# Moving one more C product of each batch from VectorE to GpSimd in a state-space scan

**Profile.** How to read it: one execution, slowest core, us unless ns; L and a number is a source line. 1 busy time by engine, 2 the same in 40 slices (tenths; PEclk the granted TensorE clock), 3 DMA queues, 4 the chain that set the end, 5 groups by cost and what they waited for, 6 DMA issues and landing times. The chain is left out here.

```text
span 3469.8 us, 60158 instructions
## 1 busy us (share of the span) xinstructions
PE 2919.1 (84%) x21554; PEld 2098.7 (60%) x21563; DVE 2347.0 (68%) x5371; ACT 1664.6 (48%) x3106; POOL 1140.9 (33%) x772
## 2 busy tenths in 40 slices
PE   5888888888779997477589999999889978987997
PEld 3666666666556775244355555555456756876987
DVE  5999999999963444799756666666334435653665
ACT  3666667667642342345324455555434435642332
POOL 2888888888830000000000000000000002234666
PEclk9989999999987998788869999999878988967999
DMA  3212121212110001000110111111011230034553
GB/s 126 98 49 98 49 97 49 97 49 97 49 65 21 16 13 36 18 0 1 36 19 11 21 21 21 21 21 21 6 64 31 52 54 17 1 150 172 187 196 126
DMA packets 59716, 197.31 MB, mean 57 GB/s; under 512 B 12607, under 2 KB 36927, under 8 KB 49511
## 3 DMA queue, kind: packets, MB, share of 16 engines
q1 hardware_dynamic: 54215, 179.91, 16.3%
q0 software_dynamic: 5280, 14.44, 1.1%
HBM read 153.46 MB, written 15.36 MB: 49 GB/s over the span
## 5 line engine op out<-in xcount | busy, mean ns | idle before, releaser
L360 POOL TENSOR_TENSOR mamba_u<-mamba_dtx,mamba_bc 128x1024 f32<-128x1024 f32 x256 | 598.5, 2362 | 144.2 <-PE mamba_ps_y L623 144.1
L446 ACT ACTIVATE mamba_ps_decay<-mamba_dt,mamba_a 128x256 f32<-128x256 f32 x1024 | 426.2, 463 | 218.6 <-DVE mamba_hc L533 153.0
L524 DVE TENSOR_TENSOR_SCAN mamba_ps_decay<-mamba_ps_decay,mamba_u 128x1024 f32<-128x1024 f32 x192 | 439.3, 2288 | 11.1 <-POOL mamba_u L360 11.1
L1778 ACT ACTIVATE self_prob<-self_ps_t 128x1024 f32<-128x1024 f32 x256 | 255.1, 1023 | 199.8 <-DVE self_ps_t L1887 169.5
L2005 PE MATMUL self_ps_s<-self_qk 16*128 16x256 f32 x1968 | 297.3, 422 | 56.4 <-DVE self_top L1876 48.3
L2031 PE MATMUL self_ps_t<-self_qk 20*128 20x256 f32 x2048 | 302.1, 416 | 1.8 <-ACT self_prob L1778 1.8
L1876 DVE CUSTOM_DVE_ANT_0 self_sums<-self_ps_s,self_bias 128x256 f32<-128x256 f32 x492 | 179.3, 421 | 154.6 <-PE self_ps_s L2005 140.8
L1310 DVE TENSOR_REDUCE cross_top<-cross_ps_s 128x8 f32<-128x960 f32 x128 | 148.2, 1158 | 192.7 <-PE cross_ps_s L1441 192.7
L1716 POOL TENSOR_TENSOR self_ao<-self_part 128x512 f32<-128x512 f32 x16 | 20.4, 1277 | 778.2 <-DVE self_part L1904 778.2
L2005 PEld LDWEIGHTS self_ps_s<-self_qk 16*128 16x128 f32 x1968 | 177.9, 195 | 151.9 <-DVE self_top L1876 93.8
L533 DVE TENSOR_TENSOR mamba_hc<-mamba_ps_decay,mamba_bc 128x1024 f32<-128x1024 f32 x192 | 235.1, 1224 | 9.9 <-DVE mamba_ps_decay L524 2.6
(11 more groups left out here) (423 smaller groups left out, 6351.2 us busy)
## 6 DMA issues: line engine op xcount, KB each, us to landing
mamba_bc<-mamba_rows SPq DMA_DIRECT2D x32, 2048.0 KB, 9.5
dealt<-in_moe_w_dram SPq DMA_DIRECT2D x39, 1024.0 KB
self_qk<-self_stage SPq DMA_DIRECT2D x128, 96.0 KB, 3.8
cross_q<-cross_q SPq DMA_DIRECT2D x32, 224.0 KB, 3.0
experts_got<-rows SPq DMA_DIRECT2D x39, 128.5 KB, 2.3
X<-in_x_dram SPq DMA_DIRECT2D x4, 1024.0 KB, 8.7
cross_q<-cross_topT SPq DMA_DIRECT2D x256, 2.0 KB
scratch<-X SPq DMA_DIRECT2D x16, 256.0 KB, 6.8
```

The source lines that it names most:

```text
L360: nc.gpsimd.tensor_tensor(u[:, g % NU, :, :], dtx[k][:, m:m + 1, :].broadcast_to([P, Q, N]), bc[k][:, Q * q:Q * (q + 1), :], ALU.mult).the ...
L446: ins = nc.scalar.activation(decay_of(g)[:, s, :], dt[k][:, m, :], ACT.Exp, scale=a[:, m, Q * q + s:Q * q + s + 1])
L524: nc.vector.tensor_tensor_scan(flat(h_of(g)), flat(decay_of(g)[:, :, :]), flat(u[:, g % NU, :, :]), 0.0, ALU.mult, ALU.add).then_inc(h_rea ...
L1778: nc.scalar.activation(prob[n % RING][:, 2 - 2 * e:4 - 2 * e, :, :].rearrange("p j a n -> p j (a n)"), ps_t[1 - e][:, :, :], ACT.Exp).then ...
```

**Old kernel.**

| what | value |
|---|---|
| time, median of 3 | 3480.41 us (3462.2 to 3494.49) |
| the profiled execution | 3472.03 us, its span 3469.8 us |
| state-space stage in the profile | up to about 1000 us |
| 650 to 766 us, two batches: VectorE busy | 110.88 of 116 us |
| the same: PE / GpSimd / ScalarE busy | 99.18 / 97.52 / 80.80 us |
| u on GpSimd (L360) | 256 of 2362 ns |
| scan on VectorE (L524), into PSUM | 192 of 2288 ns |
| C product on VectorE (L533) | 192 of 1224 ns |

**Computes.**

```python
def step(state, ins):
    dt_t, x_t, b_t, c_t = ins
    decay = jnp.exp(dt_t[..., None] * a)
    state = decay * state + (dt_t * x_t)[..., None] * b_t[:, None, :]
    y_t = jnp.einsum('bdn,bn->bd', state, c_t) + D * x_t
    return (state, y_t)
...
_, ys = lax.scan(step, state0, xs)
y = ys.transpose(1, 0, 2) * jax.nn.silu(gate)
return hidden + y @ out_w.T + out_b
```

**Modification.** GpSimd makes the C product of group 10 too (the third group of the third block), in the u buffer of that group. TensorE's sum of group 10 moves from its step 11 to its step 12, ahead of the sum of group 11. All places that derive from `BY_POOL` follow: where the scan of group 10 writes (the u buffer, not PSUM), which semaphore the next decay and the next u in the same buffer wait for, and the order of the ring of three `hc` buffers.

```diff
@@ -211,7 +211,7 @@
     G = MC * QG
     NU = 4
     RESET = 1.0e20
-    BY_POOL = tuple(g for g in range(G) if g % QG == 0)
+    BY_POOL = tuple(g for g in range(G) if g % QG == 0 or g == 10)
     by_dve = lambda g: sum(x not in BY_POOL for x in range(g))
     NH = 3
     LEAD = 1
@@ -638,9 +638,9 @@
 
             def adds(i, k, t):
 
-                if t > 1 and (t - 2) % QG == 0:
+                if t - 2 in BY_POOL:
                     add_up(i, k, t - 2)
-                if t > 0 and (t - 1) % QG:
+                if t > 0 and t - 1 not in BY_POOL:
                     add_up(i, k, t - 1)
```

**Predicted.** The prediction took a cycle through several engines, with GpSimd's unbroken chain to the scan of group 15, to set the state-space stage's period; 16 x 2.3 = 37 us on 3480.4 gave likeliest 3517 us, range 3499 to 3533.

**After the run.** Run time went up by 1.5%.

The changed kernel took 3526.22 us (median of 4, 3516.74 to 3548.75) against 3487.01 us of the kernel before in the same rounds: ratio 1.0154, 95% interval 1.0114 to 1.0194, so 1.5% slower, 3534 us on the 3480.41 of the table. The profiled execution took 3516.74 us, span 3515.0.

The account below looks back on a forecast made before the run.

Parts of the forecast that it names:

- The period is a cycle through four engines, and VectorE's relief brings nothing: State-space stage: the 58.0 us period cycles through several engines; the 1.22 us of product taken from VectorE turns into waiting.
- GpSimd's chain from the u of group 12 to the scan of group 15 grows by 2.3 us: GpSimd, state-space stage: one more product, 2.31 us, behind the u of group 12 in the chain that scan 15 awaits.
- TensorE sums groups 10 and 11 about 3 us later and "has caught up before group 12's product ends": TensorE, state-space stage: sums about 3 us later hold scan 13 to about 638.4, no later than its u does.
- Scan 15 "and all that follows move by 2.3 us in each batch": State-space stage: nothing upstream lets the u of group 12 start earlier, so each batch's scan 15 and everything after shift 2.3 us.
- The sum: Whole kernel: 16 x 2.3 = 37 us added to 3480.4 us, likeliest 3517 us.
- The range: Whole kernel's time after the change: 3499 to 3533 us, likeliest 3517 us.
- Slower by over 1%: Whole kernel: outcome given chance 0.56, against 0.41 for within 1% and 0.03 for faster by over 1%.

**Why the prediction came out too low, and what of it held.**

The main cause of the outcome, 1.54% slower: the added product of 2.3 us lies in an unbroken chain of GpSimd that a scan waits for. With one more GpSimd operation put at that place of the kernel before, and nothing else changed, the kernel took 1.0116 times the time before, and the period, the time from one batch to the next, was 61.44 us, that of the changed kernel, where it had been 58.03. With the added product cut to 8 of 256 time steps (0.25 us) in the changed kernel the ratio was 0.9969. Of the 3.41 us that a period grew, 2.3 are this operation; the other 1.1 are TensorE at half clock.

- **The period is a cycle through four engines, and VectorE's relief brings nothing.** Right. VectorE was busy for 55.47 of 58.03 us, which looks like the bound, but with 1.0 us of product taken from it in each batch and nothing added elsewhere, the period stayed at 58.03 us and the kernel at 1.0007 of its time. The C product takes 2356 ns on GpSimd and 1224 ns on VectorE, so the moved product cost twice what it saved, and the saving was worth nothing. The Trainium skill ("GPSIMD Engine Reference", 3.1 Elementwise) has GpSimd 1.96 times as slow as VectorE at a two-input fp32 addition of 2048 elements; the trace, with 1024 elements and a factor of 1.92, agrees.
- **GpSimd's chain from the u of group 12 to the scan of group 15 grows by 2.3 us.** Right: 14.03 us became 16.30.
- **TensorE sums groups 10 and 11 about 3 us later and "has caught up before group 12's product ends".** This step failed. It was taken that TensorE's work after the later sum of group 10 would run at the speed of the trace before. In fact TensorE stood idle for 3.93 us in front of that sum, its granted clock fell to 0.50, and the sums and gate matmuls behind it took nearly twice as long (1.97 us in place of 1.04, 3.62 in place of 1.98). It was done with the sum of group 11 5.2 us later in the period than before, and it started the sum of group 12 3.5 us after the product had ended (675.33 against 671.84), where it had started it at once (642.93 against 642.88). The gating product of VectorE waited 2.76 us and the next batch's first u 2.75 us.
- **Scan 15 "and all that follows move by 2.3 us in each batch".** This failed with it, and it is the term of the sum that was mis-sized: 2.3 us a period were forecast, 3.41 measured. What follows the scan of group 15 was taken at its old length, and it grew by 1.1 us: 0.53 us up to the next batch's first scan and 0.62 us from there to the scan of group 4, where the input projection took 6.04 us in place of 5.43. Catching up would not have been enough. With idle TensorE kept at work ahead of the sum of group 10 alone, it was ready for the sum of group 12 in time, and the period was still 61.44 us, with the projection at 6.51 us. With it kept at work at four places of the changed kernel and three of the kernel before, the projections took 3.72 us in both and the periods differed by 2.33 us, the added operation alone. That the projection's length goes into the period one for one shows in a single trace too, that of the changed kernel with the product cut: three batches with projections of 6.78, 6.00 and 5.61 us were 59.60, 58.82 and 58.44 us long.
- **The sum** counted 16 batches of 2.3 us, 37 us. Fifteen periods of 3.41 us are 51 us, and in the traces the last matmul of the stage came 50.0 us later; 1.54% of 3487.01 are 54 us, with an interval of 40 to 68. The forecast of 3517 us thus fell short by about 14 us for the mis-sized term; the rest is within the noise of the whole kernel.
- **The range** of 3499 to 3533 us held the median of 3526.22, but the ratio put on the first median before gives 3534, just above it. "Slower by over 1%", held likeliest at 0.56, came true.

**What to carry to other kernels.**

An engine that is busy for 96% of a period need not set it: look for the waits it still has, follow each back, and move work only off the chain that they end. Work moved to an engine with idle time costs its full length where it lands in a stretch that runs without a pause and whose end another engine waits for. And where a change makes TensorE wait longer, price what follows the wait at the lower clock too.

**What the runs showed of the hardware that was not expected.**

Three kernels with different additions had the same period: the changed one, the one with GpSimd's extra operation alone, and the changed one with TensorE kept at work ahead of the sum of group 10 all ran at 61.44 us within 0.03 us over their last seven periods, though the stretches at half clock lay at different places. Filling one idle stretch of 3.9 us kept the granted clock at 1.00 behind it, and the loss came back whole: the input projection took 6.51 us where it had taken 6.04, and the period stayed at 61.44 us. Only with the idle time ahead of the projection filled too was the clock at 1.00 through it, and the 1.1 us gone. Here a filler had to be judged by the period and not by the matmuls right behind it. Filling was also worth little by itself: in the kernel before, with the projection down from 5.43 to 3.72 us, the period went from 58.03 to 57.88 us and the ratio was 0.9997. The Trainium skill ("TensorE: Matmul & The Clock Gate", Part 1: The HAM clock gate) says that the default state is throttled and activity releases the throttle, with two levels, 1.2 and 2.4 GHz; the traces agree on the levels, with granted clocks of 0.50 and 1.00 in stretches that lie within one state. Why it is just 61.44 us in all three was not settled.
